# Context scores and context sums of the first attention, four pairs of heads at a time

**Trace summary.** The page is one execution under the profiler, slowest core; times in us unless marked ns, Lnnn a source line. Parts: engine busy times, 40 slices in busy tenths (PEclk is TensorE's granted clock), DMA queues, the critical chain, the costliest instruction groups (busy, mean ns, idle before and its releaser), DMA issues. The chain is left out here.

```text
span 839.1 us, 13889 instructions
## 1 busy us (share of the span) xinstructions
PE 757.6 (90%) x4624; PEld 437.3 (52%) x4624; DVE 467.0 (56%) x1061; ACT 375.2 (45%) x564; POOL 380.9 (45%) x371
## 2 busy tenths in 40 slices
PE   5899999999999999999999999988999288468991
PEld 4555556446555655555645645545666145345551
DVE  4635454565465457456456456665444348866663
ACT  4455464464555464464445355323333254233440
POOL 6434533453544465443365364454222404775552
PEclk9999999999999999999999999998999689769996
DMA  9999999910000000000002000410211600132225
GB/s 227 139 144 142 139 141 139 150 56 1 2 1 2 0 14 2 1 1 1 1 14 101 1 2 1 101 29 13 55 40 29 206 4 15 38 74 74 71 64 170
DMA packets 69116, 50.45 MB, mean 60 GB/s; under 512 B 4052, under 2 KB 62296, under 8 KB 69048
## 3 DMA queue, kind: packets, MB, share of 16 engines
q1 hardware_dynamic: 65528, 42.30, 31.1%
q0 software_dynamic: 3520, 7.27, 2.6%
HBM read 20.07 MB, written 29.47 MB: 59 GB/s over the span
## 5 line engine op out<-in xcount | busy, mean ns | idle before, releaser
L804 ACT ACTIVATE PT<-PSUM 128x1024 f32<-128x1024 f32 x128 | 128.0, 1025 | 164.5 <-PE PSUM L1559 163.6
L640 POOL TENSOR_TENSOR PSUMS<-PSUMS,PT 128x1024 f32<-128x1024 f32 x64 | 152.0, 2375 | 101.7 <-ACT PT L804 97.2
L1201 DVE TENSOR_REDUCE TOPS<-PSUM 128x2 f32<-128x1024 f32 x128 | 151.5, 1220 | 53.3 <-PE PSUM L1523 53.3
L640 POOL TENSOR_TENSOR PSUMS<-PT 128x1024 f32<-128x1024 f32 x32 | 76.3, 2385 | 162.4 <-ACT PT L804 162.4
L1577 PE MATMUL PSUM<-PT,BIG 128*64 128x512 f32 x512 | 130.8, 611 | 0.8 <-ACT OT L817 0.8
L1398 PE MATMUL PSUM<-BIG,XGT 128*128 x170 | 87.3, 619 | 2.8 <-issue 1.6
L1191 DVE TENSOR_TENSOR QL<-PSUM,QH 128x512 fp32r<-128x512 f32 x32 | 22.1, 692 | 97.4 <-ACT QH L784 97.4
L1559 PE MATMUL PSUM<-TOPROW,MINUS 64*128 64x512 f32 x320 | 63.7, 394 | 0.6 <-ACT TOPROW L789 0.6
L1155 DVE TENSOR_TENSOR SIL<-SIL,PSUM 128x256 f32<-128x256 f32 (+1 forms) x62 | 32.2, 519 | 56.7 <-ACT SIL L727 53.3
L810 ACT ACTIVATE PTC<-PSUM 32x1024 f32<-32x1024 f32 x32 | 32.5, 1015 | 62.2 <-PE PSUM L1559 62.2
L1559 PE MATMUL PSUM<-QH,KH 64*128 64x512 f32 x256 | 57.4, 444 | 0.3 <-DVE KL L1193 0.3
(11 more groups left out here) (253 smaller groups left out, 1400.3 us busy)
## 6 DMA issues: line engine op xcount, KB each, us to landing
lists_d<-EMPTY SPq DMA_DIRECT2D x3, 2730.0 KB, 50.3
lists_b<-EMPTY SPq DMA_DIRECT2D x3, 2470.0 KB, 47.9
BIG<-in_L_ffn_w SPq DMA_DIRECT2D x2, 2048.0 KB, 9.3
lists_d<-EMPTY SPq DMA_DIRECT2D x1, 2665.0 KB, 49.3
XG<-lists_d SPq DMA_DIRECT2D x39, 65.0 KB, 1.9
lists_b<-EMPTY SPq DMA_DIRECT2D x1, 2405.0 KB, 22.8
W2ALL<-in_L_ffn_w SPq DMA_DIRECT2D x4, 512.0 KB, 6.1
PT<-results_d SPq DMA_DIRECT2D x8, 256.0 KB, 4.7
```

The costliest lines, as they stand in the source:

```text
L640: pool.tensor_tensor(PSUMS[:, i % 2], PTT[:, i % 2, 0] if kt == 1 else PSUMS[:, i % 2], PTT[:, i % 2, kt], ALU.add).then_inc(s_ps, 1)
L804: act.activation(PTT[:, i % 2, kt], PSUM[:, place:place + 2, :], ACT.Exp, scale=DH ** -0.5).then_inc(s_exp, 1)
L1201: dve.tensor_reduce(TOPS[:, c, 0, :], PSUM[:, place:place + 2, :], AX.X, ALU.max).then_inc(s_max, 1)
```

**Old kernel.**

| what | us |
|---|---|
| median of 3 executions (839.58 to 842.63) | 839.76 |
| the profiled execution, own time | 840.94 |
| its span in the trace | 839.1 |
| TensorE busy | 757.6 (90%) |
| VectorE busy | 467.0 (56%) |
| ScalarE busy | 375.2 (45%) |
| GpSimd busy | 380.9 (45%) |

**Computes.**

```python
q = lat @ Wq                                       # lat: (4, 512, 128)
kv_input = jnp.concatenate([x, lat], axis=1)       # tokens and context
k, v = jnp.split(kv_input @ Wkv, 2, axis=-1)       # split into 16 heads of 64
dots = jnp.einsum('bhid,bhjd->bhij', q, k) * scale
attn = jax.nn.softmax(dots, axis=-1)
out = jnp.einsum('bhij,bhjd->bhid', attn, v)
return out @ Wout
```

**Patch.** The context scores leave the loop over single pairs. The queries of four pairs are kept unrounded (`QF`, copied by ScalarE), as are the context keys (`KCF`), and a step `context_scores` computes all four pairs at once with plain float32 matmuls: pair p writes the 32 PSUM rows from 32 p on. There are two matmuls for each head and pair, the product and the maximum. One exponential takes all 128 rows. The context's weighted sums leave `pv`: a step `context_sums` makes two pairs at once in banks of its own, and VectorE adds them to the kept sums (`context_add`). The order of an iteration is new. The maxima of four pairs are kept (`TOPROW`); `QF` and `TOPROW` lie in memory that the first experts' gate weights take later, so their load is issued after the last scores of the attention, in two parts.

```diff
-            "ADD E O0 O1 A B rows C s0 s1 P0 qk V P2 D p0 p1 t0 s2 t1 O2 p2 s3 t2 t3 p3 t4 s4 p4 mt "
-            "OUT O3").split()
+            "E A B PC CA0 C CA1 O0 ADD CS V qk p0 p1 t0 s0 t1 p2 t2 D s1 t3 p3 t4 P0 P2 s2 s3 rows mt O1 OUT "
+            "O2 O3").split()
...
+        for g in range(2 * B):
+            put(GROUP * g + GROUP - 1, "CS", "context_scores", g)
+            for half in range(2 if g < 2 * B - 1 else 0):
+                put(GROUP * (g + 1) + 1, "PC", "context_sums", (g, half))
+                put(GROUP * (g + 1) + 1, f"CA{half}", "context_add", (g, half))
...
+        rest = [("e_tables", 0), ("kv_copies", 0), ("context_sums", (last, 0), 2, 2)]
+        rest += [("pv", (ALL - 1, kt)) for kt in range(3)] + [("rows", ALL - 1), ("context_add", (last, 0))]
+        rest += [("one_over", (last, c)) for c in range(4)] + [("pv", (ALL - 1, 3)), ("context_sums", (last, 1), 4, 2),
+                 ("context_add", (last, 1)), ("masks", 0)]
...
-            sp.dma_start(W1G.rearrange("p (e n) -> p e n", e=E), w1[:, :, 0:F_B].rearrange("e p n -> p e n")).then_inc(ld_w1, 16)
...
+            sp.wait_ge(s_sc, context_of(2 * B - 1))
+            gates_of(0, E - 1)
+            sp.wait_ge(s_sc, len(scored))
+            gates_of(E - 1, E)
...
                 elif name == "qk":                                  # ScalarE
+                    if a >= GROUP:
+                        act.wait_ge(s_sc, context_of(a // GROUP - 1))
+                    act.activation(QF[:, a % GROUP, :], PSUM[:, place, :], ACT.Copy).then_inc(s_qkh, 1)
...
-                        act.activation(PTC[p * M:(p + 1) * M, g % 2], PSUM[b * M:(b + 1) * M, place:place + 2, :], ACT.Exp,
-                                       scale=DH ** -0.5).then_inc(s_exp, 1)
+                elif name == "context_scores":
+                    act.activation(PTC[:, a % 2], PSUM[:, place:place + 2, :], ACT.Exp, scale=DH ** -0.5).then_inc(s_exp, 1)
...
+                elif name == "context_add":                         # VectorE
+                    dve.tensor_tensor(ot, ot, PSUM[:, sums_at[a]:sums_at[a] + 2, :], ALU.add).then_inc(s_on, 1)
...
-                            high, low = (KH[r, k, c], KL[r, k, c]) if kt < KT else (KCH[r, pr, :], KCL[r, pr, :])
+                elif name == "context_scores":                      # TensorE
+                    for step in range(2):
+                        if step:
+                            pe.wait_ge(s_toprow, GROUP * (a + 1))
+                        for p in range(GROUP):
+                            for h in range(2):
+                                r = slice(DH * h, DH * h + DH)
+                                lhs = (KCF[r, half * GROUP + p, ctx_b], MINUS[r, 0:M].bitcast(F32))[step]
+                                rhs = (QF[r, p, :], TOPROW[r, p, :].bitcast(F32))[step]
+                                last = pe.matmul(PSUM[p * M:(p + 1) * M, place + h, :], lhs, rhs, start=step == 0, stop=step == 1)
...
-                            last = pe.matmul(dst, VC[own, b, pr // GROUP, h * DH:(h + 1) * DH], PTC[own, g % 2, h, :],
-                                             start=False, stop=True)
+                elif name == "context_sums":
+                    for k in range(2):
+                        p = 2 * half + k
+                        own = slice(p * M, (p + 1) * M)
+                        for h in range(2):
+                            last = pe.matmul(PSUM[DH * h:DH * h + DH, place + k, :], VC[own, b, g % 2, h * DH:(h + 1) * DH],
+                                             PTC[own, g % 2, h, :], start=True, stop=True)
```

More of the change, by code:

```diff
@@ L99, in build @@
         KCH = sb("KCH", PAIRS, P, dt=F32R)
-        KCL = sb("KCL", PAIRS, P, dt=F32R)
+        KCF = sb("KCF", PAIRS, P)
         TOPS = sb("TOPS", TPB, 2, 2)
         TOPT = sb("TOPT", P + 16 * TPB)
-        TOPROW = sb("TOPROW", S, dt=F32R)
         MINUS = sb("MINUS", P, dt=F32R)
+        with ExitStack() as queries:
+            QF = queries.enter_context(nc.sbuf_tensor("QF", [P, GROUP, S], F32))
+            TOPROW = queries.enter_context(nc.sbuf_tensor("TOPROW", [P, GROUP, S], F32R))
         BIG = sb("BIG", 3, KT * INNER)
@@ L262, in build @@
         s_spread = sem("spread")
[L263 removed]
+        s_kc, s_kch, s_kcf = sem("context_keys"), sem("context_keys_high"), sem("context_keys_kept")
         s_vctx, s_vc = sem("v_ctx"), sem("v_ctx_kept")
@@ L307, in build @@
         s_cadd = sem("c_added")
-        TAKES_BANKS = {"values", "context_values", "qk", "top", "max_turn", "scores", "spread", "out", "a_turn", "r0_turn", "r0_logits", "r0_run"}
+        TAKES_BANKS = {"values", "context_values", "qk", "top", "max_turn", "scores", "context_scores", "context_sums", "spread", "out", "a_turn", "r0_turn", "r0_logits", "r0_run"}
         ITERATION = (
-            "ADD E O0 O1 A B rows C s0 s1 P0 qk V P2 D p0 p1 t0 s2 t1 O2 p2 s3 t2 t3 p3 t4 s4 p4 mt "
-            "OUT O3").split()
+            "E A B PC CA0 C CA1 O0 ADD CS V qk p0 p1 t0 s0 t1 p2 t2 D s1 t3 p3 t4 P0 P2 s2 s3 rows mt O1 OUT "
+            "O2 O3").split()
         beside = [{} for _ in range(ALL + 1)]
@@ L359, in build @@
         order = [("qk", 0), ("context_keys", 1)] + first_top[0:2] + [("values", (0, 0))] + first_top[2:4] + [("values", (0, 1))]
-        order += first_top[4:] + [("max_turn", 0), ("context_low", 1), ("counters", 0)]
-        instead = [[("values", (0, 2))], [], [("values", (0, 3))], [("context_values", 0)], [("spread_rounded", 0)]]
+        order += first_top[4:] + [("max_turn", 0), ("context_kept", 1), ("counters", 0)]
+        instead = [[("values", (0, 2))], [], [("values", (0, 3))], [("context_values", 0), ("spread_rounded", 0)]]
         for i in range(ALL):
@@ L383, in build @@
         b = B - 1
-        rest = [("e_tables", 0), ("kv_copies", 0)]
-        rest += [("pv", (ALL - 1, kt)) for kt in range(3)] + [("rows", ALL - 1)]
-        rest += [("one_over", (last, c)) for c in range(4)] + [("pv", (ALL - 1, kt)) for kt in range(3, KT + 1)] + [("masks", 0)]
+        rest = [("e_tables", 0), ("kv_copies", 0), ("context_sums", (last, 0), 2, 2)]
+        rest += [("pv", (ALL - 1, kt)) for kt in range(3)] + [("rows", ALL - 1), ("context_add", (last, 0))]
+        rest += [("one_over", (last, c)) for c in range(4)] + [("pv", (ALL - 1, 3)), ("context_sums", (last, 1), 4, 2),
+                 ("context_add", (last, 1)), ("masks", 0)]
         rest += [("kv", 0), ("kv_kept", 0), ("spread", GROUP * last, 0, 2), ("spread", GROUP * last + 2, 4, 2), ("ex", 0), ("ex", 1),
@@ L394, in build @@
                  ("ev", 3), ("eh", 4), ("ec", 4), ("ed", 4), ("ev", 4)]
-        order_a, place, out_at = [], 0, {}
+        order_a, place, out_at, sums_at = [], 0, {}, {}
         for name, a in order:
@@ L400, in build @@
                 out_at[a] = order_a[-1][2]
+            if name == "context_sums":
+                sums_at[a] = order_a[-1][2]
         for name, a, *banks in rest:
@@ L404, in build, with scores_of, context_of @@
                 out_at[a] = order_a[-1][2]
+            if name == "context_sums":
+                sums_at[a] = order_a[-1][2]
+        scored = [(name, a) for name, a, place, banks in order_a if name in ("scores", "context_scores")]
+        SCORED = {step: i + 1 for i, step in enumerate(scored)}
+        def scores_of(i):
+            return SCORED["scores", (i, KT - 1)]
+        def context_of(g):
+            return SCORED["context_scores", g]
         order_c = [(step.rstrip("0123"), int(step[-1])) for step in (
@@ L478, in sync_program, with gates_of @@
                              w2.rearrange("e (c p) n -> c p e n", p=P)[c]).then_inc(ld_w2, 16)
-            sp.wait_ge(s_sc, (KT + 1) * ALL)
+            def gates_of(first, end):
+                sp.dma_start(W1G.rearrange("p (e n) -> p e n", e=E)[:, first:end, :],
+                             w1[first:end, :, 0:F_B].rearrange("e p n -> p e n")).then_inc(ld_w1, 16)
+            sp.wait_ge(s_sc, context_of(2 * B - 1))
+            gates_of(0, E - 1)
+            sp.wait_ge(s_sc, len(scored))
+            gates_of(E - 1, E)
             for which in range(2):
@@ L630, in pool_program @@
                     i, kt = a
-                    pool.wait_ge(s_exp, (KT + 1) * i + kt + 1)
+                    pool.wait_ge(s_exp, SCORED[name, a])
                     if i == 0:
@@ L642, in pool_program @@
                 elif name == "masks":
-                    pool.wait_ge(s_sc, (KT + 1) * ALL)
+                    pool.wait_ge(s_sc, len(scored))
                     pool.memset(CMASK[:, :], 1.0).then_inc(CMASKS.sem, 1)
@@ L652, in pool_program @@
                     pool.wait_ge(s_rows, ALL // 2)
-                    pool.wait_ge(s_pv, ALL)
+                    pool.wait_ge(s_bc, 4 * (2 * B - 1) + 2)
                     pool.memset(TOPC, 0.0).then_inc(CMASKS.sem, 1)
@@ L781, in scalar_program @@
                     if a >= 2:
-                        act.wait_ge(s_sc, (KT + 1) * (a - 1))
```

(108 more changed lines are left out.)

**Estimate beforehand.** TensorE was taken to bound the first attention. Four pairs would cost 4.0 to 6.0 us instead of 8.4, eight groups giving back 19 to 35 us, small order and end effects about cancelling: 812 us expected, range 800 to 828 us.

**Outcome.** The kernel now needs 4.2% less time.

| | before | after |
|---|---|---|
| median of 8 executions, us | 839.94 (838.85 to 842.63) | 804.50 (803.13 to 807.49) |
| ratio, 95% interval | | 0.9581 (0.9564 to 0.9598) |
| profiled execution, own time, us | 840.94 | 803.25 |
| its span, us | 839.1 | 801.4 |

The account below looks back on a forecast made before the run.

Parts of the forecast that it names:

- TensorE bounds the stretch, so work taken out shortens the span: First attention: TensorE busy 100.00 of 100 us between 300 and 400 us; each microsecond removed shortens the span about as much.
- Removed: 8.4 us for four pairs: Attention, TensorE: a pair's context scores, 1.11 us, and context weighted sum, 1.00 us, go; 8.4 us for four pairs.
- Added: 2.0 us for the sums, 2.0 to 4.0 for the scores, 19 to 35 us gained: Attention, TensorE: four pairs' new matmuls cost 4.0 to 6.0 us instead of 8.4; eight groups give back 19 to 35 us.
- the better case: Joint context scores of four pairs: eight places run at once, 2.0 us; 4.0 us if only four do.
- The other engines have room: Attention: ScalarE drops 24 of 32 exponentials and gains a query copy per pair; VectorE gains sixteen additions; both have room.
- Order, late load and last addition cancel: New iteration order gains perhaps a microsecond or two; late weight load and last addition cost about as much at the end.
- Slower if the matmuls only run in pairs, 853 us: New attention matmuls run only in pairs: scores alone 8.0 us a group, kernel about 853 us; slower given 0.08.

**Why the prediction was right in its direction and its range, and its gain 7.5 us too small.**

The main cause of the measured gain (839.94 to 804.50 us, ratio 0.9581, interval 0.9564 to 0.9598) is TensorE work that four pairs now share, in a stretch where TensorE has next to no idle time. Eight small matmuls in eight places of the array run in the time that two took: the context sums of four pairs fell from 4 x 1.00 to 1.05 us, their context scores from 4 x 1.11 to 1.88 us. TensorE's busy time inside the attention fell by 41.3 us. In steps from the 840.4 us that the kernel before took beside these runs: the new order alone brought 2.8 us (837.6), the joint sums with it another 17.7 (819.9), and the joint scores the last 15.4 (804.5).

- **TensorE bounds the stretch, so work taken out shortens the span.** Right: 41.3 us of TensorE's work went, and the kernel is 35.4 us shorter.
- **Removed: 8.4 us for four pairs.** Right as a reading, 8.44 by the starts of successive matmuls, but in the old order. With the new order alone a pair's context scores took 1.02 us instead of 1.11, so part of this sum is the order's; by it and by the last group, whose two halves of sums run apart, the distances make 44.1 us of what is 41.3.
- **Added: 2.0 us for the sums, 2.0 to 4.0 for the scores, 19 to 35 us gained.** This step was mis-sized. The scores took 1.88 us, the better case. For the sums I priced the two halves as one after the other; they use different rows of the array and ran together, 1.05 us instead of 2.0. The 41.3 us of work that went are above the range that I gave for the gain.
- **The other engines have room.** Right on average, wrong in one place. VectorE is busy for 62% of the span, but in the iteration that adds a group's sums, two additions of 1.2 us stand ahead of the remainders that free TensorE's banks: in four of seven groups a gap of 0.74 us, 3.0 us in all. With the additions cut to 8 columns the gaps are gone, and the kernel took 800.3 us.
- **Order, late load and last addition cancel.** About so: the new order alone took 837.6 us against 840.4, the end of the attention lost 2.1 us (some 0.7 of it by a lower clock, 0.89 for 1.00). The first expert's matmul shows no wait for the late load: TensorE's idle time ahead of that line is 2.7 us in all and was 2.8.
- **Slower if the matmuls only run in pairs, 853 us.** It didn't happen, but it was the right thing to fear: with the scores unrounded and pair by pair the kernel took 844.5 us, 24.6 more than with rounded ones pair by pair. (The 853 us price only the scores in pairs and leave the sums at 2.0 us.)

That the forecast of 812 us came so near is partly luck, for two errors in it partly cancel. It counted on 28 us less work, and 41.3 us went; and of this 6.2 us came back, 4.1 as waits inside the attention, which it left out, and 2.1 at its end, of which it allowed for a microsecond or two.

The Trainium skill, page "TensorEngine Tiling (Array Packing)", section "Tiling Modes", lists 64x32 and 32x64 as modes of eight tiles, and says that tiles work independently. The trace agrees: eight matmuls of either shape in 0.88 to 1.05 us.

**What to carry to other kernels.**

Small matmuls that leave most of the array empty are worth collecting: here two unrounded ones of 32 rows by 64 columns took 1.00 us and eight in different places 1.05. Give several of them different places, in rows and in columns, and price them by how many places the whole neighbouring run uses, not call by call. Plainer arithmetic was only cheap where it filled the array: the same unrounded scores lost 24.6 us pair by pair and gained 15.4 four at a time. Price an instruction in the order in which it will stand: by the old order's distances the joint scores were worth 20.5 us, and TensorE's busy time gave 15.7. And when the bounding engine gets faster, look at what stands in the queue of the one that frees its banks: VectorE was busy for only 62% of the span, and two additions ahead of the key instruction still cost about 4 us.

**What the runs showed of the hardware that was not expected.**

Matmuls of different places did not hold one another up. With product and maximum in alternation, pair by pair, the trace shows all sixteen records of the products starting from 314.64 us and all sixteen of the maxima from 315.53 us, 1.92 us in all, though each pair's maximum stands ahead of the next pair's product in the program. The Trainium skill, page "TensorE: Matmul & The Clock Gate", section "Step-by-step: what each phase is for", says that only weight loads are pulled ahead and matmuls stay in program order; the trace of this run, as its records are labelled, differs, and by its time (803.9 us against 804.5) the order costs nothing. If each maximum had waited for its product and held up what follows, five rounds of about 0.94 us, an estimate from the 1.88 us of the change's two rounds, would have made 4.7 us of a group.
